# A graph layer on one core: more PSUM banks for the mix, and another order of work at the head of the message loop

## What was changed

The mix goes through all eight banks instead of two, so it waits for VectorE only from the ninth product on; from the third product on it also waits for the last filter work in the banks that it now takes, and the first run in each pair of banks waits for the last mix addition there. VectorE does the first group's scalar parts after the sixth addition, then two additions, the first group's messages, the second group's scalar parts, two more additions, the second group's messages and the third group's scalar parts. SyncE loads the first rows of the first two groups ahead of its waits, waits for the scatters last, and asks for the third group's records (and so all later ones) only when the first group's gathered rows have landed.

```diff
+        MIX_BANKS = [6, 7, 0, 1, 2, 3, 4, 5]
...
+            sp.wait_ge(runs_ready, 1)
+            READ_AHEAD = 2
+            rows_ahead = [[first_row(run) for run, _, _ in SCHEDULE[q]] for q in range(READ_AHEAD)]
+            sp.wait_ge(router_ready, 1)
+            sp.wait_ge(regions_blank, 16 * (2 * X8 + BLANKS))
+            sp.wait_ge(empty_scattered, 16 * (NCOL - LOOPED))
             for c in range(RING):
                 sp.wait_ge(scattered[c], landed(c))
-            sp.wait_ge(empty_scattered, 16 * (NCOL - LOOPED))
-            sp.wait_ge(router_ready, 1)
-            sp.wait_ge(regions_blank, 16 * (2 * X8 + BLANKS))
-            sp.wait_ge(runs_ready, 1)
...
+                if q == READ_AHEAD:
+                    sp.wait_ge(gathered[0], gathers(0))
                 if q == LATE_RECORDS:
                     sp.wait_ge(y_psum, NB)
...
-                v.tensor_tensor(X[0:NT, n, :], X[0:NT, n, :], PS[0:NT, 6 + n % 2, :], ALU.add)\
+                v.tensor_tensor(X[0:NT, n, :], X[0:NT, n, :], PS[0:NT, mix_bank(n), :], ALU.add)\
...
-            for n in range(NB):
+            for n in range(6):
...
                 add_mix(n)
-                if n == 6:
-                    for c in range(RING):
-                        dve.wait_ge(scattered[c], landed(c))
-                    dve.wait_ge(empty_scattered, 16 * (NCOL - LOOPED))
-                    dve.wait_ge(acc_zero, ZERO_PARTS)
-                    scalar_parts(0)
-                    for t in range(TPQ):
-                        onehot_of(0, t)
-                elif n == 7:
-                    scalar_parts(1)
-                elif n == 8:
-                    messages(0)
-                    for t in range(TPQ):
-                        onehot_of(1, t)
+            for c in range(RING):
+                dve.wait_ge(scattered[c], landed(c))
+            dve.wait_ge(empty_scattered, 16 * (NCOL - LOOPED))
+            dve.wait_ge(acc_zero, ZERO_PARTS)
+            scalar_parts(0)
+            for t in range(TPQ):
+                onehot_of(0, t)
+            add_mix(6)
+            add_mix(7)
+            messages(0)
+            scalar_parts(1)
+            for t in range(TPQ):
+                onehot_of(1, t)
+            add_mix(8)
+            add_mix(9)
+            messages(1)
             scalar_parts(2)
-            messages(1)
...
-                if n >= 2:
-                    pe.wait_ge(mix_added, n - 1)
+                elif n == 2:
+                    pe.wait_ge(h_ready, STEPS)
...
+                if n >= len(MIX_BANKS):
+                    pe.wait_ge(mix_added, n - len(MIX_BANKS) + 1)
...
-                    elif n == 0 and r == PSS - 1:
-                        pe.wait_ge(mix_added, NB)
+                    elif n == 0:
+                        pe.wait_ge(mix_added, max(m for m in range(NB) if mix_bank(m) // 2 == r) + 1)
```

More of the change, by code:

```diff
@@ L667, in gps_layer, with mix_bank @@
         assert EARLY_ADDED == EARLY_TILES - 1 and ADD_SLOTS[-1] < SLOTS
+        MIX_BANKS = [6, 7, 0, 1, 2, 3, 4, 5]
+        def mix_bank(n):
+            return MIX_BANKS[n % len(MIX_BANKS)]
         def w_bank(m, j):
@@ L771, in _, with first_row @@
                 load_beta(e)
+            def first_row(run):
+                c = table_entry(run)
+                return sp.value_load(run_row[0:1, c:c + 1], min_val=0, max_val=(NCOL - SIZES[run[0]]) * P)
+            sp.wait_ge(runs_ready, 1)
[4 more added lines that the diff above has]
+            sp.wait_ge(empty_scattered, 16 * (NCOL - LOOPED))
             for c in range(RING):
                 sp.wait_ge(scattered[c], landed(c))
-            sp.wait_ge(empty_scattered, 16 * (NCOL - LOOPED))
-            sp.wait_ge(router_ready, 1)
-            sp.wait_ge(regions_blank, 16 * (2 * X8 + BLANKS))
-            sp.wait_ge(runs_ready, 1)
             for q in range(GROUPS):
@@ L789, in _ @@
                 t0 = 0
-                for run, at, n in SCHEDULE[q]:
-                    c = table_entry(run)
-                    row = sp.value_load(run_row[0:1, c:c + 1], min_val=0, max_val=(NCOL - SIZES[run[0]]) * P)
+                for piece, (run, at, n) in enumerate(SCHEDULE[q]):
+                    row = rows_ahead[q][piece] if q < READ_AHEAD else first_row(run)
                     rows = rec_dram[ds(row + at * P, n * P), :].rearrange("(p t) r -> p (t r)", t=n)
@@ L2200, in mix @@
                     pe.wait_ge(router_ready, 1)
-                if n >= 2:
-                    pe.wait_ge(mix_added, n - 1)
+                elif n == 2:
+                    pe.wait_ge(h_ready, STEPS)
+                    pe.wait_ge(fT_ready, STEPS)
+                    pe.wait_ge(w_act, STEPS)
+                    pe.wait_ge(w_dve, STEPS * (STEP - 1))
+                if n >= len(MIX_BANKS):
+                    pe.wait_ge(mix_added, n - len(MIX_BANKS) + 1)
                 for k in range(KD):
-                    last = te.matmul(PS[0:NT, 6 + n % 2, :], XTQ[:, n, k, :], MO[:, k, :], start=(k == 0),
+                    last = te.matmul(PS[0:NT, mix_bank(n), :], XTQ[:, n, k, :], MO[:, k, :], start=(k == 0),
                                      stop=(k == KD - 1))
@@ L2323, in _ @@
                 mix(n)
[L2325 to L2328, removed]
             def sums(q):
```

## What the kernel has to compute

```python
xn = _layernorm(x)
# graph part: per edge, gathered source rows times a filter W of the edge's features
sj, vj = xs[idx_j], xv[idx_j]
h = shifted_softplus(f_ij @ Wf1 + bf1)
W = (h @ Wf2 + bf2) * rcut_ij[:, None]
x_ij = ...                     # products of sj, vj, the edge's direction and W
agg = segment_sum(x_ij, idx_i) # edges sorted by idx_i
# mix part: softmaxed queries times a context of keys and values, then Wo, bo
x = x + graph(xn, agg, ...) + mix(xn, ...)
x = x + experts(_layernorm(x), ...)
```

## Where the time went without the edit

| what | before |
|---|---|
| time, median of 3 | 1275.28 us |
| the profiled execution's time | 1273.96 us |
| its span | 1271.9 us |
| TensorE matmuls busy | 1186.9 us (93%) |
| VectorE busy | 1072.9 us (84%) |
| ScalarE busy | 810.2 us (64%) |
| GpSimd busy | 870.8 us (68%) |
| line 2340, matmuls of `sums` on gathered rows | 290.7 us in 644, idle before them 5.8 us |
| line 2345, matmuls of `sums` on messages | 290.6 us in 644, idle before them 0.0 us |

### Profiler output for the unedited kernel

The page is one execution under the profiler, slowest core; times in us unless marked ns, Lnnn a source line. Parts: engine busy times, 40 slices in busy tenths (PEclk is TensorE's granted clock), DMA queues, the critical chain, the costliest instruction groups (busy, mean ns, idle before and its releaser), DMA issues.

```text
span 1271.9 us, 16288 instructions
## 1 busy us (share of the span) xinstructions
PE 1186.9 (93%) x4134; PEld 702.7 (55%) x4134; DVE 1072.9 (84%) x1998; ACT 810.2 (64%) x1812; POOL 870.8 (68%) x795
## 2 busy tenths in 40 slices
PE   4999999989999999899999999999999999877995
PEld 3676666767776664344444444444444444866882
DVE  6958999999998995699999999999999997589335
ACT  3667777767777660576767767767677674664330
POOL 6357777777777775688888888888788881053650
PEclk8989999999999999999999999999999999977996
DMA  9247876887899966998898888988888871554557
GB/s 277 59 153 293 301 265 250 319 304 261 293 326 352 307 228 229 348 314 298 312 311 305 311 308 304 317 303 309 317 302 310 306 265 39 202 194 138 183 171 235
DMA packets 106608, 337.67 MB, mean 265 GB/s; under 512 B 16782, under 2 KB 17802, under 8 KB 100372
## 3 DMA queue, kind: packets, MB, share of 16 engines
q0 software_dynamic: 57264, 188.75, 41.3%
q1 hardware_dynamic: 49252, 147.88, 35.2%
HBM read 211.27 MB, written 125.30 MB: 265 GB/s over the span
## 4 chain that ended last, share of the span: by engine, by line
PE 71%; DVE 12%; DMA 7%; issue 4%; ACT 3%; POOL 2%; SPq 0%; DVEq 0%; POOLq 0%; ACTq 0%
PE PS L2340 21%; PE PS L2345 20%; PE PS L2272 10%; PE PS L2461 6%; DVE RR L1588 4%; PE PS L2124 3%; DMA edge_records<-RR 2%; PE PS L2102 2%; PE PS L2134 2%; DMA RR<-node_table,RR 2%; POOL edge_records L956 1%; DVE h_low L1581 1%; PE PS L2439 1%; PE PS L2270 1%; PE PS L2232 1%
## 5 line engine op out<-in xcount | busy, mean ns | idle before, releaser
L993 POOL DMA_INDIRECT RR<-node_table,RR x322 | 446.0, 1385 | 112.0 <-issue 64.1
L1253 ACT ACTIVATE RR<-RR 128x256 f32<-128x256 f32 x966 | 394.5, 494 | 194.3 <-PE PS L2345 156.5
L956 POOL DMA_INDIRECT edge_records<-RR x316 | 315.8, 999 | 108.3 <-issue 71.7
L2340 PE MATMUL PS<-RR 128*125 128x512 f32 x644 | 290.7, 594 | 5.8 <-DVE RR L1779 5.8
L2345 PE MATMUL PS<-RR 128*125 128x512 f32 x644 | 290.6, 594 | 0.0
L2340 PEld LDWEIGHTS PS<-RR 128*125 128x125 f32 x644 | 120.3, 188 | 163.1 <-issue 146.4
L2345 PEld LDWEIGHTS PS<-RR 128*125 128x125 f32 x644 | 121.4, 189 | 156.6 <-issue 156.6
L1588 DVE TENSOR_TENSOR RR<-PS,RR 128x512 f32<-128x512 f32 x237 | 160.5, 685 | 23.5 <-PE PS L2272 22.9
L2272 PE MATMUL PS<-wf_high,h_high 128*128 128x512 f32 x316 | 148.6, 470 | 12.5 <-DVE RR L1588 12.1
L1779 DVE TENSOR_TENSOR RR<-RR 128x1536 f32<-128x1536 f32 (+1 forms) x81 | 140.9, 1739 | 0.0
L2272 PE MATMUL PS<-wf_high,h_low 128*128 128x512 f32 x316 | 126.3, 400 | 0.0
(11 more groups left out here) (355 smaller groups left out, 1789.8 us busy)
## 6 DMA issues: line engine op xcount, KB each, us to landing
RR<-edge_records SPq DMA_DIRECT2D x48, 1040.0 KB, 6.6
expert_inputs<-RR SPq DMA_DIRECT2D x8, 2313.0 KB, 16.4
RR<-edge_records SPq DMA_DIRECT2D x27, 520.0 KB, 4.9
RR<-edge_records SPq DMA_DIRECT2D x15, 780.0 KB, 5.5
RR<-in_L_ffn_beta_w SPq DMA_DIRECT2D x8, 1024.0 KB
expert_w_raw<-in_L_ffn_expert_w SPq DMA_DIRECT2D x8, 1024.0 KB, 7.1
RR<-edge_records SPq DMA_DIRECT2D x31, 260.0 KB, 5.0
edge_records<-RR POOLq DMA_INDIRECT x322, 3.8
```

What stands on the lines that cost most here:

```text
L956: g.indirect_dma_start(out=rec_dram, out_offset=place, in_=ST[:, j, :], in_offset=None).then_inc(scattered[c], 16)
L993: g.indirect_dma_start(out=GB[q % GBS][:, t, 1:5, :].rearrange("p k n -> p (k n)"), out_offset=None, in_=tab_dram, in_offset=bass.Indirect ...
L1253: last = a.activation(message_slot(q)[:, t, k:k + 5:4, :], GB[q % GBS][:, t, 0:k + 3:k + 2, :], ACT.Copy, scale=record_slot(q)[:, t, 4 * C ...
L2340: te.matmul(PS[0:NT, 2 * (r % PSS), :], OH[q % OHS][:, t, 0:NT], GB[q % GBS][:, t, 1:5, :].rearrange("p k n -> p (k n)"), start=(n == 0), ...
```

## Expected

At most 8.6 us could be won (waits of 1.0 and 5.8 us, clock 1.8 us). It took 1.0 from the fifth group's chain and 0.7 from the earlier start: 1275.3 - 1.7 = 1273.6 us, 8 in 10 between 1269.5 and 1276.8.

## On the chip

Change in run time: +0.41%.

| what | before | after |
|---|---|---|
| time, median of 20 runs each | 1274.15 us | 1280.05 us |
| ratio of the times | | 1.0041 (95%: 1.0030 to 1.0052) |
| the profiled execution's time | 1273.96 us | 1280.56 us |
| its span | 1271.9 us | 1278.5 us |
| TensorE matmuls busy | 1186.9 us | 1186.3 us |

A forecast was written before the change was run, and what follows sets the result against it.

The forecast's parts named there:

- the steady loop never waits, and only its start counts: Steady message loop: TensorE never waits in it, so only what moves the loop's start moves the kernel's end.
- Holding records back only reorders that traffic, and may leave the engines idle for 1 to 2 us: Second to fourth groups' rows: DMA engines already busy 0.92 and 0.93, so most of the gain is lost again.
- the hold shortens the landing of the first group's last gather from 7.81 us to perhaps 4 us: First group's gathered rows: holding back the third group's records shortens their landing from 7.81 us to perhaps 4 us.
- the loop's start hangs on the fifth group, whose chain starts 1.0 us earlier: Loop start: fifth group's records (7.01 us) and last gather (7.16 us) don't shorten; their chain only starts 1.0 us earlier.
- the eight banks take 1.0 us off the mix: Mix: eight banks remove TensorE's 1.0 us wait for a bank, so the last mix ends that much earlier.
- rows read ahead save 0.7 us ahead of the first record read: Between last scatter and first record read: register loads of 0.48 us and smaller ones go, some 0.7 us.
- the gap ahead of the first sums goes: Between mix and first group's sums: with messages first TensorE goes straight on, and the 1.9 us gap goes.
- The granted clock: Stretch before the loop: granted clock of 0.93 over 26 us costs about 1.8 us, counted among what could be won.
- The way to the other side that the forecast named, with 1278 us: Idle DMA engines and late third-group vector work start the fourth group's sums 3 us later; slower by over 0.3%: 0.10.
- Its second reason: VectorE: the third group's vector work, now behind the second group's messages, comes late; part of the 3 us delay.

## Afterwards

### Why the prediction was wrong

The prediction gave 1273.6 us, a gain of 1.7 us, for a change that measured 0.41% slower, 1280.05 us against 1274.15 us. It started from 1275.3 us, the median of three runs; from the median of twenty its sum would give 1272.5 us, further off.

The main cause of the loss is the one new wait ahead of the third group's records. Added alone to the old kernel it made it 0.42% slower (1279.08 us against 1273.37 us); with it taken out of the new kernel the time was 1272.48 us, no slower than the old kernel's 1273.37 us (recorded ratio 0.9983, 0.9968 to 0.9999). The longer the hold, the larger the loss: with a wait of 2.1 us, ended by the first group's records, the ratio to before was 0.9998; of 7.7 us, by its gathered rows, 1.0041; of 13.4 us, by the second group's gathered rows, 1.0075.

It works through a row of steps that the trace shows; the times are counted from each kernel's first record read. SyncE stood 7.7 us until the first group's gathered rows had landed, and asked for the third group's records at 9.9 us instead of 3.4 us. Around the end of this wait the DMA engines moved 96 to 273 GB/s for 6 us instead of 333 to 435 GB/s. GpSimd, which issues one gather every 1.25 us in order, waited 3.79 us for these records and started that group's gathers at 16.0 us instead of 12.8 us. The fourth group's gathers, behind them in the same queue, ended 2.9 us later (25.2 us against 22.4 us), and the last of them took 10.68 us to land, until its rows were ready 10.8 us after its issue; before it was 8.9 us. In both kernels a read of 1040 KB of about 12 us was under way then (12.0 and 11.9 us); why the gather took 1.8 us longer isn't shown. VectorE takes up the fourth group's scalar parts ahead of the third group's messages, so TensorE waited 4.81 us for these and began the third group's sums 4.7 us later than before. Behind this gap 8 matmuls ran at the lower clock (5.36 us), and up to the fourth group's sums 1.3 us more were lost, 6.0 us in all. The wait of 6.50 us ahead of the second group's sums cost nothing: they started 27.3 us after the first record read, against 27.1 us before.

The Trainium skill, DMA: Bandwidth & Descriptors, section "Issuing engines are not separate DMA queues", says that transfers of SyncE and GpSimd run on the same 16 engines and interleave. The trace agrees: with the third group's records out of the way the first group's rows were ready 9.3 us after the first record read instead of 13.5 us. That is the whole merit of holding them back. It let TensorE begin the first group's sums 3.8 us earlier (17.2 us against 21.0 us after the first record read), and the next wait took all of it.

Point by point:

- **That the steady loop never waits, and only its start counts: right.** In every run the time from the fourth group's sums to the end of the span was the same within a few us (724.9 to 729.3 us; 728.6 us before and 727.8 us after), and the shift of those sums (6.0 us from the first record read) is the size of the loss.
- **"Holding records back only reorders that traffic, and may leave the engines idle for 1 to 2 us": this step failed.** The DMA share of 500 to 519 us fell from 0.92 to 0.77, which is 0.15 x 19 = 2.9 us of idle engines. More important, the forecast priced the hold in bandwidth alone, and so put nothing for it in its sum. It is a latency put in series: rows landed (510.4 us), then records asked for (511.11 us), then 6.0 us until GpSimd went on (517.15 us), with a serial queue of gathers behind it. The hold measured 0.42% by itself.
- **That the hold shortens the landing of the first group's last gather from 7.81 us to perhaps 4 us: right.** It landed in 3.5 us.
- **That the loop's start hangs on the fifth group, whose chain starts 1.0 us earlier: wrong after the change.** That chain did start at the last mix product, and its records landed in 6.96 us. But the fourth group's gathers had slipped so far that their rows held up the third group's sums by 4.7 us; the fourth group's sums, which need the fifth group's scalar parts first, then followed without a wait. The forecast took the binding chain of the old trace as given, and did not ask how late the groups ahead of it might come before one of them took its place. The margin was small: before, the fourth group's rows were ready 31.3 us after the first record read and the fifth's at 38.7 us, and one turn of the loop body, about 7 us, lies between them.
- **That the eight banks take 1.0 us off the mix: nearly right, and worth nothing.** The mix took 34.49 us instead of 35.20 us, 0.7 us less. Alone the banks gave a ratio of 1.0003: the next waits, for data, took it.
- **That rows read ahead save 0.7 us ahead of the first record read: about right.** From the landing of the last scatter to that read it was 1.1 us before and, by the scatter's issue at 498.15 us and its 2.7 us to landing, about 0.3 us after. The hold outweighed it.
- **That the gap ahead of the first sums goes: right.** TensorE went from the mix straight into them at 518.35 us. It then waited longer ahead of the second group's, as the forecast said it would, and nothing was won or lost by that.
- **The granted clock: left out of the forecast on the costly side.** The forecast counted 1.8 us in what could be won at most. With the eight banks alone this stretch had a clock of 1.00 instead of 0.93, and the time didn't fall (1.0003). Behind the two gaps 8 matmuls took 5.35 and 5.36 us instead of 3.60 us, and the granted clock of 519 to 545 us fell from 0.93 to 0.81. With 12 idle products put into the two gaps of the new kernel the loss was 0.26% instead of 0.41%; the intervals of these two ratios overlap, so the clock's share, by the trace 1.3 us and at most some 1.8 us, is likely and not shown.
- **VectorE's order: not the cause.** With the old order put back and the hold kept the ratio was 1.0032. The order only decides where the loss sits: in the old one the third group's late rows hold up the second group's sums (35.4 us after the first record read instead of 27.1 us), in the new one the fourth group's hold up the third's.
- **The way to the other side that the forecast named, with 1278 us, was the right one in kind.** It had the idle DMA engines and the late third group, gave the fourth group's sums 3 us and stopped there. They came 6.0 us late. Its second reason, the third group's vector work placed behind the second group's messages, was not it: without the hold the same order had that work 27.4 us after the first record read instead of 22.7 us, and no loss was measured.

### What to carry to other kernels

Before a transfer is held back to let another one through, find the first instruction that needs it and count back: the landing time of the transfer, the serial issue of whatever depends on it, and the queue behind. If the hold ends later than that moment, it is a wait in series, and most of what it lasts beyond it arrives at the end (here a hold 5.7 us longer cost some 4.3 us more); a hold that ended when the first group's records had landed cost nothing against before here, and one that ended when the rows gathered by them had landed cost 0.4%. Take the slack of the neighbours of the binding chain into account too, since a change that delays them makes one of them the chain. And a removed wait that is followed by a wait for data, like the bank wait here, is worth nothing until the data come sooner.

### What the runs showed of the hardware

- TensorE ran at its lower clock behind some gaps (granted clock 0.81 of 519 to 545 us in the changed kernel, 1.00 with the gaps filled by idle products). Of its two levels, 2.4 and 1.2 GHz, 8 matmuls at full clock took 3.60 to 3.67 us, and behind gaps of 3.91, 4.81 and 6.50 us they took 6.50, 5.36 and 5.35 us. The longest gap did not give the slowest group. The Trainium skill, TensorE: Matmul & The Clock Gate, section "What's actually happening", says that the gate knows these two states alone and sets them by how busy the array has been. The trace agrees with two states as far as the slow groups took 1.5 to 1.8 times 3.60 us, less than twice, and the next 8 matmuls 3.60 us: the return to full clock fell inside the slow group. Behind waits of 2.23 and 2.94 us (no hold, 4 idle products) 8 matmuls took 3.67 us, but behind one of 2.55 us in the kernel with the longer hold 5.37 us. So the length of the gap alone doesn't tell the clock behind it; what does, no run here shows.
- A gather of one tile took 6.3 us in the median from issue to landing between 498 and 545 us in the kernel before and 6.7 us in the changed one, and 10.68 us for the one that ended the wait there. That one was issued at 526.40 us, while a read of 1040 KB was under way that had been asked for at 521.61 us and took 12.0 us to land.
- Less traffic at one moment let the next landing come sooner, but not by as much as the hold lasted: the first group's rows were ready 4.2 us earlier (9.3 against 13.5 us) for a hold of 7.7 us.
